# The transfers of the shift rows in two attention stages, moved from SyncE's queue to ScalarE's

## The chip, the cores and the metric

The kernel runs on one core of a Trainium2 chip, as one program. The metric is the device time of one execution in microseconds; a kernel's figure is the median of its runs.

## What is computed

The reference is a two-layer model on x of shape 8 x 512 x 256. Four blocks follow each other, each added to x: a cross attention over a context (16 heads of 16 columns), a block with causal self attention and a mixture of 8 experts of which each token uses 2, a second cross attention (one head of 256), and a gated feed-forward with integer weights. The change touches the two attentions with 16 heads:

```python
scores = jnp.einsum('bqhd,bkhd->bhqk', qh, kh)      # first: mask; second: causal
attn = jax.nn.softmax(scores, axis=-1)
ctx = jnp.einsum('bhqk,bkhd->bqhd', attn, vh)
```

## The kernel before

`build` (line 2454) runs the stages one after the other: t0 (projections of the first attention), a0 (`phase_attention`, not causal), t1, a1 (`phase_attention`, causal), t2, ex (experts), la (second cross attention and feed-forward). `phase_attention` (line 816) is the same function for a0 and a1.

It loops over 32 groups G, one for four heads of one batch entry. For each group TensorE computes the scores twice. In the first pass (`score`, line 1014) queries stand in the rows of PSUM, and VectorE takes the maximum of each row (`top`, line 1161, tile `a_nm`). In the second pass (`shifted`, line 1037, tile `a_psE`) keys stand in the rows and the maximum is already taken off: it enters the product as two more contraction rows, held in the query tile `Q6`. ScalarE takes the exponential (line 1153, tile `a_prob`, for some buffers named `wall`), and TensorE weighs the values with it (`weigh`, line 1049, tile `a_psO`). The first pass runs two groups ahead of the second (`LA = 2`).

The way of the maxima into `Q6` is what the change is about. ScalarE writes them as 16-bit parts (`part_high`, line 1132), TensorE turns them (`turn`, line 1065), and ScalarE copies the result from PSUM into the four rows of `nrow` (`shift_rows`, line 1125, the copy at line 1130). Then two transfers of 2 KB each carry these rows into `Q6` (line 957), on SyncE's queue. These are the shift rows. TensorE waits for them at the start of each group:

```python
for G in range(G_ALL):
    pe.wait_ge(nrow_in[G % 2], 32 * (G // 2 + 1))
    for j in range(U):
        shifted(G, j)
```

SyncE's program is a list in a fixed order (lines 972 to 997). In iteration G it sends the shift rows of group G + 1 (it waits for the copy first), then issues one load of heads (`heads.load`, line 180: four transfers, 384 KB together, and a mask row in a0). In a0 it then stores one prepared expert weight (`pair_store`, line 967, tile `s_ew`) and loads one raw weight for GpSimd (`raw_load`, line 960, tile `xall<-in_w`, 1 MB each), which GpSimd splits into two 16-bit parts beside the attention. The load of heads in iteration G is for the head block `G // 2 + 3`; its tile is one of four, and in even iterations SyncE first waits until the exponentials of group G - 1 are done (line 984). In a1 iterations 4 to 11 also load 256 KB of expert weights (line 993).

ScalarE's program goes through the exponentials of a group in order: 16 units in a0, 12 in a1 (`units`, line 874). `part_high` of the next group stands ahead of unit 3 (a1: 2), and the copy of the next group's rows ahead of unit 9 (a1: 8), line 1147. There are three buffers `a_psE`, so that the products for unit u + 3 wait for the exponential of unit u (line 1044).

Of the kernel before, what the change touches and what calls it, by code (L numbers as in the profile page):

```python
# [25 lines left out]
G_ALL = B * NG  # L26
# [137 lines left out]
KROWS = 3 * HD  # L164
EROWS = KROWS + 2
RT = 64
# [649 lines left out]
def phase_attention(nc, c, causal, scr, vall, oall, heads, extra, spare, prep, late_out):  # L816
# [4 lines left out]
    K6, Q6, ident, identh, idm, cmq, cmk = (heads.k, heads.q, heads.ident, heads.identh, heads.idm, heads.cmq,  # L821
                                            heads.cmk)
    nm = [c.sb(f"nm{s}", [P, TT, 2, 2]) for s in range(NM_BUF)]
    nparts = [c.sb(f"nparts{s}", [P, TT * 2, 2], F16) for s in range(2)]
    nrow = [c.sb(f"nrow{s}", [4, S], F16) for s in range(2)]
# [12 lines left out]
    nrow_in = [c.sem(f"nrow_in{s}") for s in range(2)]  # L838
# [14 lines left out]
    def prob_of(unit):  # L853
        return prob[unit % NP_BUF // 4][:, unit % 4]

    def slot(G):
        return (G // 2) % SLOTS
# [7 lines left out]
    def e_width(t):  # L865
        return S - t * P if causal else S
# [15 lines left out]
    def misc(k):  # L882
        return ("misc", k, 0)
# [15 lines left out]
    def banks(use):  # L899
        return 2 * (place[use] % 2)  # L900

    with nc.Block() as block:
# [45 lines left out]

        @block.sync
        def _(sp):  # L950
            def shift_rows(G):

                s, p0 = slot(G), (G % 2) * 2
                sp.wait_ge(nrow_ready, G + 1)
                for e in range(2):
                    at = e * RT + KROWS + 1
                    sp.dma_start(Q6[s][at:at + 1, p0:p0 + 2, :], nrow[G % 2][2 * e:2 * e + 2, :]
                                 ).then_inc(nrow_in[G % 2], 16)

            def raw_load(i):  # L960
                src, n, dst, scale, integer = prep[i]
                if i >= 2:
                    sp.wait_ge(pair_ready, i - 1)
                raw = raws[i % 2][:, 0:n].rearrange("p (c f) -> p c f", c=src.shape[1])
                sp.dma_start(raw.bitcast(I32) if integer else raw, src).then_inc(raw_in[i % 2], 16)

            def pair_store(i):
                src, n, dst, scale, integer = prep[i]
                sp.wait_ge(pair_ready, i + 1)
                sp.dma_start(dst, prepared[i % 2][:, :, 0:n]).then_inc(pair_out[i % 2], 16)  # L970

            shift_rows(0)
            if not causal:
                raw_load(0)
                raw_load(1)
            late = [(hb, e) for hb in range(FIRST_LOADS, SLOTS) for e in range(2)]
            for G in range(G_ALL):
                if G + 1 < G_ALL:
                    shift_rows(G + 1)
                if G < len(late):  # L980
                    heads.load(sp, *late[G], qk, mask)
                if G >= 2 and G // 2 + SLOTS - 1 < NHB:
                    if G % 2 == 0:
                        sp.wait_ge(p_ready, G * NU)
                    heads.load(sp, G // 2 + SLOTS - 1, G % 2, qk, mask)
                if not causal:
                    if 3 <= G < len(prep) + 3:
                        pair_store(G - 3)
                    if 2 <= G - 1 < len(prep):
                        raw_load(G - 1)  # L990
                elif 4 <= G < 12:
                    k, half, part = (G - 4) // 4, (G - 4) // 2 % 2, slice((G - 4) % 2 * 1024, (G - 4) % 2 * 1024 + 1024)
                    sp.dma_start(scr["ew_to"][:, 5, k, half, part], scr["ew"][5, k, :, half, part]
                                 ).then_inc(scr["ew_in"], 16)
            if not causal:
                for p in range(2):
                    sp.wait_ge(pair_out[p], 16 * ((len(prep) + 1 - p) // 2))
# [118 lines left out]
        @block.scalar  # L1116
        def _(act):
            def evacuate(G):

                act.wait_ge(pv_done, TT * (G + 1))  # L1120
                if G >= 2:
                    act.wait_ge(o_ps, G - 1)
                act.copy(oT[G % 2][:], psO[:]).then_inc(oT_ready, 1)

            def shift_rows(G):

                act.wait_ge(nT_ps, G + 1)
                if G >= 2:
                    act.wait_ge(nrow_in[G % 2], 32 * (G // 2))
                act.copy(nrow[G % 2][:], psSh[0:4, banks(misc(G - 1)) + 1, 0:S]).then_inc(nrow_ready, 1)  # L1130

            def part_high(G):

                act.wait_ge(s_free, (G + 1) * NPAIR)
                if G >= 2:
                    act.wait_ge(nT_ps, G - 1)
                act.mul(nparts[G % 2][:], nm[G % NM_BUF][:].rearrange("p t x i -> p (t x) i"), 1.0 / NSC
                        ).then_inc(nparts_ready, 1)

            part_high(0)  # L1140
            shift_rows(0)
            for G in range(G_ALL):
                for k, (t, members) in enumerate(units):
                    unit, w = G * NU + k, len(members) * e_width(t)
                    if k == (2 if causal else 3) and G + 1 < G_ALL:
                        part_high(G + 1)
                    if k == (8 if causal else 9) and G + 1 < G_ALL:
                        shift_rows(G + 1)
                    act.wait_ge(e_ps, G * U + t * GH + members[-1] + 1)
                    if unit >= NP_BUF:  # L1150
                        g, old = divmod(unit - NP_BUF, NU)
                        act.wait_ge(pv_done, TT * g + units[old][0] + 1)
                    act.activation(prob_of(unit)[:, 0:w], psE[unit % NE][:, 0:w], ACT.Exp, scale=ESC  # L1153
                                   ).then_inc(p_ready, 1)
                    if k == (5 if causal else 3) and G > 0:
                        evacuate(G - 1)
            evacuate(G_ALL - 1)
# [1411 lines left out]
```

## Time and profile before

| what | us |
|---|---|
| median of three runs | 1971.67 (1968.30 to 1974.73) |
| the profiled execution | 1969.85 |
| its span from the first to the last instruction | 1967.8 |
| TensorE busy in the span | 1731.6 (88%) |
| VectorE busy | 1277.2 (65%) |
| ScalarE busy | 1084.0 (55%) |
| GpSimd busy | 588.5 (30%) |
| mean granted clock of TensorE | 0.931 |

The profile is of one execution. Its span and the time of that execution differ by 2.05 us, which lie around the instructions. In the rows PE is TensorE and PEld its weight load, DVE is VectorE, ACT ScalarE, POOL GpSimd and SP SyncE; a q behind a name (SPq, ACTq) marks the instructions that issue transfers. L957 is line 957 of the kernel. An arrow reads "written from read"; the brackets at the end of a row give the idle time before it and what ended it.

### The profile page before, as it was taken

The numbers are of one execution on the slowest core, as the hardware profiler recorded it, in microseconds if no ns is written. First come the engines' busy times: TensorE is split into PE (matmuls) and PEld (weight loads), VectorE is DVE, ScalarE is ACT, GpSimd is POOL, SyncE is SP. The second block draws the span as 40 slices with busy tenths as digits, with TensorE's granted clock in tenths as the row PEclk, the third lists the DMA queues.
The fourth block names the chain that finished last, engine by engine and source line by source line (L and its number), as shares of the span: only waits on it lengthen the run. The fifth ranks groups of instructions, "written<-read, shape, count | busy, mean of one in ns | idle before, by whom it ended". The sixth has DMA issues, their size and how long they took to land. (4 is left out here: it accounts for less than half of the span.)

```text
span 1967.8 us, 40145 instructions
## 1 busy us (share of the span) xinstructions
PE 1731.6 (88%) x13889; PEld 1066.1 (54%) x13890; DVE 1277.2 (65%) x2266; ACT 1084.0 (55%) x2089; POOL 588.5 (30%) x492
## 2 busy tenths in 40 slices
PE   7979888899799799999698499999999648999997
PEld 4632222222376444444476388888888525655655
DVE  6768877899366677876477355455555346666763
ACT  5528777888554377777442144444444235556552
POOL 5534788850241133333257300000000132322000
PEclk9989989999999799999776599999999879999999
DMA  7732666530134122110613311111111232222000
GB/s 227 238 134 89 205 195 207 187 108 17 57 109 129 49 64 77 49 50 11 258 56 121 107 48 45 48 48 45 47 48 48 96 123 77 79 82 75 32 12 22
DMA packets 105411, 182.98 MB, mean 93 GB/s; under 512 B 16424, under 2 KB 78016, under 8 KB 101440
## 3 DMA queue, kind: packets, MB, share of 16 engines
q1 hardware_dynamic: 98560, 163.41, 25.4%
q0 software_dynamic: 6144, 16.79, 2.6%
q8 instruction: 80, 1.31, 0.3%
q10 hardware_dynamic: 576, 1.05, 0.1%
q14 instruction: 51, 0.42, 0.1%
HBM read 107.01 MB, written 69.74 MB: 90 GB/s over the span
## 5 line engine op out<-in xcount | busy, mean ns | idle before, releaser
L1173 DVE TENSOR_REDUCE a_nm<-a_psS 128x2 f32<-128x1024 f32 (+1 forms) x384 | 434.5, 1175 | 59.7 <-PE a_psS L1023 48.1
L1153 ACT ACTIVATE a_prob<-a_psE 128x512 f32<-128x512 f32 (+2 forms) x660 | 336.8, 562 | 105.9 <-PE a_psE L1045 102.6
L1045 PE MATMUL a_psE<-wall 50*128 50x512 f16 (+3 forms) x1024 | 284.6, 352 | 30.5 <-DMA wall<-a_nrow 18.4
L1023 PE MATMUL a_psS<-wall 49*128 49x512 f16 (+4 forms) x1024 | 269.2, 364 | 30.1 <-DVE a_nm L1173 13.2
L1785 ACT ACTIVATE rows<-ex_psH,ex_b 128x256 f32<-128x256 f32 x312 | 130.7, 470 | 216.4 <-PE ex_psH L1816 216.4
L1816 PE MATMUL ex_psH<-ex_xT,wall 128*128 128x256 f16 x1872 | 232.6, 275 | 7.0 <-issue 3.6
L1830 PE MATMUL ex_psY<-wall,ex_hl 128*128 x1872 | 229.8, 273 | 1.4 <-DVEq L1732 0.4
L1045 PEld LDWEIGHTS a_psE<-wall 50*128 50x128 f16 x1024 | 75.1, 95 | 268.2 <-ACT a_prob L1153 111.6
L1816 PEld LDWEIGHTS ex_psH<-ex_xT,wall 128*128 x1872 | 182.8, 98 | 34.0 <-issue 12.2
L1830 PEld LDWEIGHTS ex_psY<-wall,ex_hl 128*128 128x128 f16 x1872 | 179.3, 98 | 32.0 <-issue 10.9
L1743 DVE CAST ex_hl<-rows 128x512 f16<-128x512 f32 x156 | 66.7, 427 | 182.1 <-ACT rows L1785 180.3
L1061 PE MATMUL a_psO<-a_prob,wall 128*32 128x512 f32 (+3 forms) x1576 | 166.7, 510 | 2.6 <-ACT a_prob L1153 0.7
L1153 ACT ACTIVATE wall<-a_psE 128x512 f32<-128x512 f32 x236 | 130.2, 603 | 28.6 <-PE a_psE L1045 26.8
L2019 POOL MEMSET la_identh<- 128x128 f16 x1 | 0.2, 205 | 456.6 <-POOLq L2481 456.6
L915 POOL TENSOR_SCALAR_AFFINE_SELECT a_prob<-a_prob 128x512 f32<-128x512 f32 x112 | 73.5, 656 | 164.6 <-ACT a_prob L1153 164.4
L939 POOL TENSOR_SCALAR xall<-xall 128x2048 f32<-128x2048 f32 (+2 forms) x20 | 99.6, 4981 | 61.9 <-DMA xall<-in_w 61.4
L1023 PEld LDWEIGHTS a_psS<-wall 49*128 49x128 f16 (+1 forms) x1024 | 71.7, 95 | 82.9 <-DVE a_nm L1173 53.5
L1744 DVE TENSOR_TENSOR ex_hl<-rows,ex_hl 128x512 f16<-128x512 f32 x156 | 108.1, 693 | 5.4
L1169 DVE TENSOR_REDUCE a_nm<-a_psS 128x4 f32<-128x1024 f32 x64 | 61.2, 958 | 50.2 <-PE a_psS L1031 50.2
L1031 PE MATMUL a_psS<-wall 64*128 64x128 f16 x1024 | 83.2, 224 | 0.0
L2040 POOL TENSOR_TENSOR la_var<-la_mv,la_eps 128x4 f32<-128x4 f32 x16 | 3.2, 201 | 264.2 <-DVE la_mv L2070 264.2
L947 POOL TENSOR_TENSOR xall<-xall 128x2048 f16<-128x2048 f32 (+2 forms) x20 | 75.8, 3791 | 1.7
(278 smaller groups left out, 3061.2 us busy)
## 6 DMA issues: line engine op xcount, KB each, us to landing
s_qk<-wall SPq DMA_DIRECT2D x32, 512.0 KB, 3.2
wall<-s_qk SPq DMA_DIRECT2D x128, 128.0 KB
xall<-in_w SPq DMA_DIRECT2D x16, 1024.0 KB, 12.2
s_ew<-xall SPq DMA_DIRECT2D x16, 1024.0 KB, 9.2
wall<-s_ew SPq DMA_DIRECT2D x14, 1024.0 KB, 10.2
rows<-s_xs SPq DMA_DIRECT2D x39, 256.0 KB, 2.6
s_ys<-ex_yo SPq DMA_DIRECT2D x39, 256.0 KB, 2.2
t_xin<-in_x SPq DMA_DIRECT2D x16, 512.0 KB, 4.1
```

The lines of the kernel that those rows point to most:

```text
L939: pool.tensor_scalar(raw, raw, scale, None, ALU.mult).then_inc(prep_own, 1)
L947: pool.tensor_tensor(pair[:, LOW], raw, pair[:, HIGH], ALU.subtract).then_inc(pair_ready, 1)
L1023: last = pe.matmul(psS[:, bank, col:col + n], Q6[s][at:at + SROWS, pr, t * P:(t + 1) * P], K6[s][at:at + SROWS, pr, 0:n], start=True, stop ...
L1031: last = pe.matmul(psS[:, banks(use) + x, col + t * P:col + n], idm[at:at + RT, u + 1 - x, :], cmq[at:at + RT, u + 1 - x, :], start=False, ...
L1045: last = pe.matmul(psE[unit % NE][:, col:col + w], K6[s][at:at + EROWS, pr, t * P:(t + 1) * P], Q6[s][at:at + EROWS, pr, S - w:S], start=T ...
L1061: last = pe.matmul(psO[c4 * HP:(c4 + 1) * HP, S - w:S], vall[:, at:at + HP], prob_of(G * NU + k)[:, col:col + w], start=t == 0, stop=t == ...
L1153: act.activation(prob_of(unit)[:, 0:w], psE[unit % NE][:, 0:w], ACT.Exp, scale=ESC).then_inc(p_ready, 1)
L1173: dve.tensor_reduce(nm[G % NM_BUF][:, t, :, i], psS[:, at:at + 2, 0:n], axis=AX.X, op=ALU.max, negate=True).then_inc(s_free, 1)
L1744: dve.tensor_tensor(hl[q][:, 1, two, :], hf[:, two, :], hl[q][:, 0, two, :], ALU.subtract).then_inc(hl_ready, 1)
L1785: act.activation(hf[:, f, :], psH[f // 2][:, f % 2, :], ACT.Gelu_apprx_tanh, bias=b1[q][:, f:f + 1], scale=1.0 / (WSCALE * XSCALE)).then_i ...
L1816: last = pe.matmul(psH[f][:, j, :], ew_to[:, ds(e, 1), 0, wp, at:at + P].rearrange("p o f -> p (o f)"), xT[q][:, xp, d, :], start=n == 0, ...
L1830: last = pe.matmul(psY[t][:, 0:D], hl[q][:, hp, fc, t * P:(t + 1) * P], ew_to[:, ds(e, 1), 1, wp, fc * D:(fc + 1) * D].rearrange("p o d -> ...
```

## The change

SyncE no longer sends the shift rows. ScalarE sends them itself, with the same two transfers into the same place and the same semaphore, on ScalarE's own queue. It does so one unit after the copy: ahead of unit 10 in a0 and unit 9 in a1. Ahead of the transfers ScalarE waits for its own copy (`nrow_ready`). What else SyncE issues keeps its order.

```diff
         @block.sync
-            def shift_rows(G):
-                s, p0 = slot(G), (G % 2) * 2
-                sp.wait_ge(nrow_ready, G + 1)
-                for e in range(2):
-                    at = e * RT + KROWS + 1
-                    sp.dma_start(Q6[s][at:at + 1, p0:p0 + 2, :], nrow[G % 2][2 * e:2 * e + 2, :]
-                                 ).then_inc(nrow_in[G % 2], 16)
...
-            shift_rows(0)
             if not causal:
                 raw_load(0)
                 raw_load(1)
...
             for G in range(G_ALL):
-                if G + 1 < G_ALL:
-                    shift_rows(G + 1)
                 if G < len(late):
...
         @block.scalar
+            def send_rows(G):
+                s, p0 = slot(G), (G % 2) * 2
+                act.wait_ge(nrow_ready, G + 1)
+                for e in range(2):
+                    at = e * RT + KROWS + 1
+                    act.dma_start(Q6[s][at:at + 1, p0:p0 + 2, :], nrow[G % 2][2 * e:2 * e + 2, :]
+                                  ).then_inc(nrow_in[G % 2], 16)
...
             part_high(0)
             shift_rows(0)
+            send_rows(0)
             for G in range(G_ALL):
...
                     if k == (8 if causal else 9) and G + 1 < G_ALL:
                         shift_rows(G + 1)
+                    if k == (9 if causal else 10) and G + 1 < G_ALL:
+                        send_rows(G + 1)
                     act.wait_ge(e_ps, G * U + t * GH + members[-1] + 1)
```

## Rows read from the trace of the kernel before

**Rows 1.** Busy time by stretch: stretch, us, PE, PEld, DVE, ACT, POOL, granted clock, DMA share, GB/s.

```profile
189.41:200.24 10.83, 10.37 (x74) 2.76 (x75) 10.11 (x11) 9.43 (x20) 0.00 (x0) 1.00 0.58 193
200.24:407.94 207.70, 181.55 (x1226) 46.42 (x1227) 171.22 (x171) 161.65 (x324) 179.16 (x53) 0.94 0.61 194
249.15:264.05 14.90, 12.39 (x74) 2.87 (x75) 10.11 (x11) 9.53 (x20) 12.68 (x4) 0.77 0.65 198
692.03:700.44 8.41, 8.02 (x106) 4.09 (x104) 6.68 (x9) 6.61 (x15) 2.63 (x5) 1.00 0.16 51
```

**Rows 2.** The list of waits, 130 to 505 us: us, times, longest.

```profile
PE a_psE L1045 <- DMA wall<-a_nrow: 16.9, 11, 2.2
```

**Rows 3.** The list of waits of SyncE's queue, whole span.

```profile
SPq L957 <- ACT a_nrow L1130: 414.1, 64, 14.6
```

**Rows 4.** The timeline of SyncE's issues, 189 to 201 us: start, us, what.

```profile
190.67 2.17 SPq L189 DMA_DIRECT2D wall<-s_qk  x4
...
194.01 0.43 SPq L965 DMA_DIRECT2D xall<-in_w  x1
200.24 1.22 SPq L957 DMA_DIRECT2D wall<-a_nrow  x2
```

**Rows 5.** The timeline from 205.5 us, where GpSimd and TensorE go on.

```profile
205.78 5.37 POOL L939 TENSOR_SCALAR xall<-xall 128x2048 f32<-128x2048 f32 x1 [31.27 <-DMA xall<-in_w]
...
206.14 0.39 PE L1045 MATMUL a_psE<-wall 50*128 50x512 f16 x1 [1.60 <-DMA wall<-a_nrow]
```

**Rows 6.** The timeline of the first row of the second stage.

```profile
664.06 1.22 SPq L957 DMA_DIRECT2D wall<-a_nrow  x2
...
666.38 0.60 PE L1045 MATMUL a_psE<-wall 50*128 50x512 f16 x1 [1.15 <-DMA wall<-a_nrow]
```

**Rows 7.** Instructions on tile a_nrow: count, ns min/median/max, first and last start.

```profile
L957 SPq DMA_DIRECT2D wall<-a_nrow x128: 558/579/655, 145.0 to 928.2; - x128
```

**Rows 8.** The same view for the stores of zeros before the experts.

```profile
L1615 SPq DMA_DIRECT2D s_xs<-ex_hl x5: 332/338/375, 1095.0 to 1101.5; - x5
...
L1615 ACTq DMA_DIRECT2D s_xs<-ex_hl x4: 343/374/431, 1096.8 to 1101.3; - x4
```

**Rows 9.** The timeline of an undisturbed group of the first stage, units 9 to 14.

```profile
178.48 1.33 ACT L1153 ACTIVATE a_prob<-a_psE 128x512 f32<-128x512 f32 x2
...
178.59 1.21 SPq L957 DMA_DIRECT2D wall<-a_nrow  x2
...
180.53 2.06 ACT L1153 ACTIVATE a_prob<-a_psE 128x512 f32<-128x512 f32 x4 [0.72 <-PE a_psE L1045]
...
181.18 0.39 PE L1045 MATMUL a_psE<-wall 50*128 50x512 f16 x1 [0.25 <-ACT a_prob L1153]
...
182.72 0.59 PE L1045 MATMUL a_psE<-wall 50*128 50x512 f16 x2
```

**Rows 10.** DMA queues by share, 1097.9 to 1099.1 us (q1 SyncE's, q10 ScalarE's).

```profile
q10 hardware_dynamic: 108, 0.22, 50.1%
q1 hardware_dynamic: 107, 0.22, 49.7%
```

**Rows 11.** GpSimd's row scatters, landing in us: 996 to 1002, then 1095 to 1105.

```profile
DMA to landing us min/median/max: 2.4/2.4/2.8
...
DMA to landing us min/median/max: 2.5/3.7/4.3
```

**Rows 12.** The timeline of an undisturbed group of the second stage, units 8 to 11.

```profile
692.03 1.20 SPq L957 DMA_DIRECT2D wall<-a_nrow  x2
...
692.34 0.60 ACT L1153 ACTIVATE a_prob<-a_psE 128x512 f32<-128x512 f32 x1 [0.34 <-PE a_psE L1045]
...
693.66 0.87 ACT L1153 ACTIVATE a_prob<-a_psE 128x512 f32<-128x512 f32 x2 [0.72 <-PE a_psE L1045]
...
694.87 0.38 PE L1045 MATMUL a_psE<-wall 50*128 50x512 f16 x1
```

**Rows 13.** DMA in the second stage behind one load of heads, 695.2 to 700.2 us.

```profile
DMA packets 91, 0.30 MB, mean 61 GB/s; under 512 B 17, under 2 KB 17, under 8 KB 91
```

## The prediction

> **What bounds the kernel now.** I read the granted clock first, then the busy time by stretches, then the list of waits, then the timeline of single groups. The two attention stages run group after group (G = 0 to 31), and only they are touched. Where nothing disturbs it, a group of the first stage takes 10.83 us, with TensorE busy 10.37, VectorE 10.11 and ScalarE 9.43; a group of the second (causal) stage takes 8.41 us, with TensorE at 8.02 and ScalarE at 6.61 [rows 1]. So TensorE and VectorE set the pace, and ScalarE has 1.40 us of slack in the first stage and 1.80 in the second.
>
> Seventeen groups in the middle of the first stage are slower: 207.70 us instead of 17 x 10.83 = 184.1, an excess of **23.6 us** [rows 1]. The waits name the cause: TensorE waited 16.9 us for the transfer of the shift rows, 11 times [rows 2]. The other 6.7 us fit the clock: the group from 249.15 took 14.90 us at a mean granted clock of 0.77, while undisturbed groups had 1.00 (2.4 GHz); after such a stop TensorE runs for a while at 1.2 GHz.
>
> Why is the row late? Not because SyncE is busy: it waited 414.1 us for the copy of the row, 64 times, once for each row [rows 3]. It is late in the queue. SyncE issued a load of heads at 190.67, then the store of a prepared weight, and a raw weight load of 1 MB at 194.01, and the next row at 200.24, done issuing at 201.46 [rows 4]. GpSimd got the raw load only at 205.78, and TensorE got the row at 206.14, 4.7 us after its issue and right behind that load [rows 5]. On an idle queue a row issued at 664.06 let TensorE go on at 666.38, 2.32 us after the start of issue [rows 6]. So some 3.6 us of the delay are the bulk transfers ahead of the row in SyncE's queue.
>
> **The change part by part.** Removed from SyncE: 64 waits and 128 transfers, with two results. The row no longer stands behind the bulk, and SyncE's loads are no longer held until the row has gone. Added to ScalarE: the wait for its own copy, and two transfers a group, behind exponential unit 9 (first stage) or 8 (second).
>
> *The gain.* If the row lands in time in every group, the excess goes: -23.6 us. It cannot give more, as the undisturbed groups do not wait for the row.
>
> *Issue time.* SyncE needs 558 to 655 ns, median 579, for each transfer [rows 7]. ScalarE's only transfers here took 374 ns median against 338 for the same shape on SyncE [rows 8], a ratio of 1.11. So two cost ScalarE about 1.3 us (1.1 by the shortest row, 1.7 by twice 655 with the longest ratio, 431 to 332).
>
> *First stage, ScalarE.* The copy ends where SyncE starts, at 178.59; unit 9 has started at 178.48, so the row can leave at the same moment as now [rows 9]. Behind the two transfers stands unit 10, whose pair with unit 9 ran from 178.48 for 1.33 us. It moves from about 179.2 to 179.95, if unit 9 keeps running while the transfers are issued. Behind it ScalarE now waits 0.72 us for TensorE until 180.53, and that takes up the 0.75 us. What is late next is TensorE's product at 181.18, which already waits 0.25 us for ScalarE: I take 0.1 us a group, 31 groups, **+3 us**. The lower bound is 0; the upper is 0.4 a group, +12, if the transfers start only when unit 9 has ended (179.08 + 1.3 = 180.4, unit 10 until 181.0, the next unit 0.4 late).
>
> *First stage, landing.* Without traffic: 178.59 + 2.32 + 0.13 (slower issue) = 181.04, and the next group starts at 182.72: 1.7 us spare. In traffic, no row of this trace shows a small transfer of one hardware queue beside bulk on the other. Two rows come near. Where ScalarE and SyncE both stored zeros, their queues got 50.1% and 49.7% of the DMA time: neither stood behind the other [rows 10]. And GpSimd's row scatters, on a third queue, landed after 2.4 us alone and after 3.7 us (at most 4.3) in that same traffic [rows 11]. So I take +1.3 us, between 0 and 1.9, which fits into the spare 1.7 but not always: **+3 us** over the 17 groups (0, to 23.6 when the row is as late as now).
>
> The Trainium skill, DMA: Bandwidth & Descriptors, section "Issuing engines are not separate DMA queues", speaks against the change: transfers run on the same 16 DMA engines whoever issues them, and spreading them saves only issue time. The equal shares of rows 10 agree with the first half; by the second half the gain would be 0, the first rival below.
>
> *Second stage, landing.* Here the row has little spare. SyncE issues it at 692.03; ScalarE must first start unit 8, at 692.34, because that exponential waits for TensorE [rows 12]. The row then lands at about 692.34 + 2.32 + 0.13 = 694.79, and TensorE wants it at 694.87: it just fits. But SyncE's loads also move. In even groups SyncE waits until the group before is done, then issues the loads of this group and the next at once; until now each followed its row. One load moves data for 5 us and more at some 60 GB/s [rows 13], two for 10, so the row of an even group (G = 2 to 24, 12 of them) leaves in the middle of that. With half of the 1.3 us I take 0.5 us of stall each: **+6 us** (0, to 15 with 1.3). ScalarE's own 1.3 us lies in the 0.72 us for which it waits until 693.66 and in unit 8's 0.60: nothing.
>
> *Weights.* The raw loads and stores also run earlier. GpSimd and the queue set their pace, and the attention never waits for them. Heads are loaded about four groups before their scores, so SyncE can fall behind by three groups without harm: 0.
>
> Sum: -23.6 + 3 + 3 + 6 = **-11.6 us**. The profiled execution took 1969.85 us, so it would become 1958.3; the median of the runs is 1.8 us above it, so I forecast **1960** for 1971.67. About 0.3%, 5.9 us, is what a measurement of this kernel tells from no change.
>
> **The rivals.**
> *The row stays late* (0.20). The DMA engines that carry it are full of bulk, and the row is told as landed only when they get to it, whatever its queue. For it: GpSimd's scatters are 1.3 us later in traffic that is short. Against it: the equal shares. Say a third of the gain, 8 us, is left, and ScalarE and the second stage cost 3 us each: 1971.7 - 8 + 3 + 3 = **1970**. The same page, section "Queues, rings and completion order", says that the increment lands only after every earlier write of that DMA engine, across its queues: that is this mechanism.
>
> *The issue blocks ScalarE* (0.08, slower). Place: behind unit 9 or 8. If exponentials and transfers don't overlap, the first stage pays the 12 us of above. In the second the row leaves when unit 8 ends, at 692.94, lands at 695.4, and TensorE stands 0.5 us in 31 groups: 16. With the other 3: 1971.7 - 23.6 + 12 + 16 + 3 = **1979**. It decides from (23.6 + 5.9) / 62 = 0.48 us a group. Against it: in the second stage ScalarE is idle there.
>
> *The burst of loads holds up the row* (0.06, slower). If in the second stage the row waits out one whole 128 KB transfer of the load, some 2 us at 60 GB/s, 12 groups lose 24, and the first stage gains little for the same reason (-8 + 3): **1991**. Against it: the equal shares again.
>
> *It does not do what it says* (0.04). If the second transfer or the copy were late rather than the queue, nothing moves: **1972**. Against it: SyncE was always there waiting.
>
> **How the numbers follow.** The forecast case has 0.62 and its own range is 1947 to 1966: all prices 0 gives 1948, and 6 us more price than I take ends the gain that can be told. The first and fourth rivals make "same", 0.24; the second and third "slower", 0.14. The range for 8 in 10 is **1947 to 1977**: it takes in no change and leaves out the slower rivals and a little of each end.
>
> **What the profile after would show.** Right: transfers of the rows on ScalarE's queue; TensorE's 16.9 us wait for them in the first stage down to a few; the stretch of 17 groups near 11 us each, at a clock of 1.00; a few us of that wait newly in the second stage, in every other group. Wrong: groups of 12 us still, or undisturbed groups of the first stage above 11.1, or of the second above 8.7.

## The result, and the profile after

The kernel got slower: 2032.75 us (median of 4 runs, 2022.84 to 2037.82) against 1970.56 for the kernel before beside it, ratio 1.031 [1.026, 1.035]. The forecast was 1960, and the range ended at 1977. The profiled execution took 2022.84 us, the shortest of the four; its span is 2021.1, 53.3 longer than before. (The size of a step is read from this execution, so it sums to 53 and not to 62.)

Where did the 53.3 us come from? The busy time by stretches of the kernel after (stretch, us, then busy time and count of PE, PEld, DVE, ACT, POOL, granted clock, DMA share, GB/s), from the first row of a stage to its last, then single stretches:

```profile
145.52:510.50 364.98, 318.06 (x2195) 79.98 (x2199) 306.19 (x304) 291.03 (x582) 210.24 (x63) 0.97 0.40 129
671.01:987.85 316.84, 265.98 (x3163) 137.79 (x3163) 203.45 (x242) 203.86 (x461) 80.15 (x122) 0.90 0.13 39
...
488.85:499.68 10.83, 10.37 (x74) 2.68 (x75) 10.11 (x11) 9.42 (x20) 0.00 (x0) 1.00 0.00 0
206.41:410.76 204.35, 173.12 (x1226) 43.82 (x1227) 170.51 (x171) 162.52 (x324) 177.40 (x53) 0.99 0.61 197
701.33:714.39 13.06, 10.14 (x108) 5.54 (x104) 6.77 (x9) 6.72 (x16) 2.64 (x4) 0.74 0.08 32
714.39:722.80 8.41, 8.03 (x108) 4.10 (x104) 6.69 (x9) 6.61 (x16) 2.64 (x4) 1.00 0.21 52
```

The same view of the kernel before, for the two whole stages:

```profile
145.01:505.38 360.37, 325.14 (x2195) 83.86 (x2199) 307.36 (x304) 289.61 (x582) 214.97 (x63) 0.95 0.43 138
664.06:927.64 263.58, 249.92 (x3163) 127.25 (x3163) 202.29 (x242) 202.83 (x461) 80.13 (x122) 0.97 0.16 49
```

The second stage is 53.3 us longer and the first 4.6; the rest of the program is 4.6 shorter. Groups that nothing disturbs still take 10.83 and 8.41 us, as before [rows 1]: ScalarE's new work costs them nothing. The seventeen groups in the middle of the first stage take 204.35 us where they took 207.70: of the excess of 23.6 us, 3.4 went. What the first stage lost it lost outside them, 8.0 us: its first row landed 6.0 us after the start of its issue and those for G = 3, 23 and 25 after 5.5 to 6.0, where all four had taken 2.2 to 2.3. In the second stage it takes 12.1 to 13.7 us from one row to the next behind the rows of G = 3, 5 and so on to 25, twelve times.

The list of waits of TensorE after, once for 145 to 511 us and once for 671 to 988 us (us, times, longest):

```profile
PE a_psE L1033 <- DMA wall<-a_nrow: 28.1, 20, 2.7
...
PE a_psE L1033 <- DMA wall<-a_nrow: 38.4, 13, 4.1
```

Before, it was 16.9 us in the first stage [rows 2] and 1.2 in the second. So the second stage waits 37.2 us more, and its 3163 matmuls, the same number, take 16.1 us more busy time, at a mean clock of 0.90 against 0.97: together 53.3, the whole of it. After a stop of some 3 us TensorE runs for a while at the lower of its two levels (1.2 GHz): in the stretch of 13.06 us, at 0.74 as a whole, the clock record has 0.50 from 706.29 to 713.11. Behind each of the twelve late rows there is such a stretch; before, there was none between 678 and 928 us.

Why are the rows late? The timeline after, of the second stage around one late row (start, us, what):

```profile
696.04 4.38 SPq L189 DMA_DIRECT2D wall<-s_qk  x8
...
700.41 0.58 ACT L1118 COPY a_nrow<-a_psS 4x512 f16<-4x512 f16 x1
...
701.33 1.17 ACTq L1126 DMA_DIRECT2D wall<-a_nrow  x2
...
706.69 0.60 PE L1033 MATMUL a_psE<-wall 50*128 50x512 f16 x1 [2.69 <-DMA wall<-a_nrow]
```

ScalarE sends the row as planned, 0.34 us after its copy. But SyncE, no longer held by that row, put two loads of heads (8 transfers) ahead of it, from 696.04 on. The row is there 5.3 us after the start of its issue, not 2.3. In the next group no load is under way, and it takes 2.2 us again. So it goes on through the stage: twelve such rows and the first one. (The first row of either stage now has loads ahead of it that stood behind it before: it landed after 6.0 and 5.2 us, where it took 2.3.) What held SyncE before was the wait for the copy of the row, 414.1 us [rows 3]; after, the waits of SyncE's queue read:

```profile
SPq L189 <- ACT a_prob L1153: 323.8, 20, 35.0
...
SPq L189 <- ACT wall L1153: 46.2, 4, 16.6
```

In the second stage it now waits only for the exponentials, in even iterations, and issues two iterations' work in one go. What the DMA engines did while the row of 701.33 waited is in the DMA view of 701 to 707 us (40 slices in tenths of all engines' time, GB/s, then queues: packets, MB, share):

```profile
DMA  5830011111111111141111111111110111111110
GB/s 164 300 82 0 0 55 55 55 55 55 55 55 55 55 55 55 55 109 55 55 55 55 55 55 55 55 55 55 41 55 27 55 61 61 55 55 55 55 55 27
...
q1 hardware_dynamic: 107, 0.35, 15.7%
q8 instruction: 1, 0.02, 1.0%
q10 hardware_dynamic: 8, 0.00, 0.2%
```

The engines as a whole are nearly idle, and the row waits all the same. Slices of 1 tenth at 55 GB/s are two or so of sixteen engines, busy without a break. The packet records say the same: after the first half microsecond q1 runs two streams of 4 KB packets, 0.16 us each, back to back, and the row's first packet on q10 comes 3.96 us after its issue, where it comes 1.2 us after it in an undisturbed group. When it comes, it takes its place inside these two streams: one stream's packet of 705.13 ends at 705.29, the row's takes 0.05 us there, and the stream goes on at 705.34; the other does the same at 705.32 and 705.36. A load's doubled halves (32 rows made from 16, `to_broadcast([2, ...])` in `load`) thus run on two engines, and the row goes over the same two (the records name no engine, but the times fit no other way), behind part of their bulk: the streams last until 709.2.

The Trainium skill, DMA: Bandwidth & Descriptors, section "Why a DMA increments its semaphore by 16 and not by 1", has the rule for this: the number of engines is the largest up to 16 that divides the slowest dimension, of those longer than 1, on both sides, and on SyncE's and ScalarE's queues the lowest-numbered engines are taken. By it a doubled half, whose outermost dimension is 2, uses two engines, and so does a row transfer, the same two. The two streams of 55 GB/s, with the row's packets inside them, agree.

### The profile page after: what moved, and what is told of

It reads as the page before. It is cut to its first block and busy times, and to the rows that moved or that the text cites. A ratio compares the mean times of both kernels' runs of the same rounds, so it can differ in the third digit from the quotient of the medians.

```text
span 2021.1 us, 40145 instructions
## 1 busy us (share of the span) xinstructions
PE 1738.3 (86%) x13889; PEld 1069.3 (53%) x13890; DVE 1277.1 (63%) x2266; ACT 1086.3 (54%) x2089; POOL 588.4 (29%) x492
## 5 line engine op out<-in xcount | busy, mean ns | idle before, releaser
L1033 PE MATMUL a_psE<-wall 50*128 50x512 f16 (+3 forms) x1024 | 294.3, 361 | 78.2 <-DMA wall<-a_nrow 66.9
L1049 PE MATMUL a_psO<-a_prob,wall 128*32 128x512 f32 (+3 forms) x1576 | 172.8, 529 | 1.9 <-ACT a_prob L1153 0.7
L939 POOL TENSOR_SCALAR xall<-xall 128x2048 f32<-128x2048 f32 (+2 forms) x20 | 99.6, 4981 | 53.7 <-DMA xall<-in_w 53.3
L1011 PEld LDWEIGHTS a_psS<-wall 49*128 49x128 f16 (+1 forms) x1024 | 72.6, 96 | 75.0 <-DVE a_nm L1173 53.3
L1019 PE MATMUL a_psS<-wall 64*128 64x128 f16 x1024 | 93.2, 236 | 0.0
L1019 PEld LDWEIGHTS a_psS<-wall 64*128 64x128 f16 x1024 | 67.9, 105 | 17.7 <-issue 6.8
```

The source lines that it names most:

```text
L939: pool.tensor_scalar(raw, raw, scale, None, ALU.mult).then_inc(prep_own, 1)
L1011: last = pe.matmul(psS[:, bank, col:col + n], Q6[s][at:at + SROWS, pr, t * P:(t + 1) * P], K6[s][at:at + SROWS, pr, 0:n], start=True, stop ...
L1019: last = pe.matmul(psS[:, banks(use) + x, col + t * P:col + n], idm[at:at + RT, u + 1 - x, :], cmq[at:at + RT, u + 1 - x, :], start=False, ...
L1033: last = pe.matmul(psE[unit % NE][:, col:col + w], K6[s][at:at + EROWS, pr, t * P:(t + 1) * P], Q6[s][at:at + EROWS, pr, S - w:S], start=T ...
L1049: last = pe.matmul(psO[c4 * HP:(c4 + 1) * HP, S - w:S], vall[:, at:at + HP], prob_of(G * NU + k)[:, col:col + w], start=t == 0, stop=t == ...
```

## The experiments

Theory A: a row waits for the bulk that is ahead of it on its DMA engines, whoever issued either; SyncE's loads, no longer behind the row, are now ahead of it. Theory B: ScalarE's queue, or its time, is the cost. (The expectations of single runs split these into A1, A2 and so on; theory C is in e1 and e2 any other difference between the programs, and in e11 ScalarE's time for the issue.) Stage times below go from the issue of a stage's first row to that of its last, in the profiled execution (before: 360.4 and 263.6; after: 365.0 and 316.8).

| kernel | median us | ratio to before | first | second |
|---|---|---|---|---|
| e1: ScalarE sends in the second stage only | 2030.24 | 1.031 [1.025, 1.036] | 360.4 | 324.5 |
| e2: ScalarE sends in the first only | 1988.67 | 1.010 [1.006, 1.013] | 371.5 | 265.8 |
| e3: loads held until the row has landed | 2004.87 | 1.016 [1.012, 1.021] | 366.7 | 284.3 |
| e4: one load in each iteration | 2009.09 | 1.018 [1.014, 1.023] | 367.8 | 297.6 |
| e5: after, loads spread | 1984.03 | 1.007 [1.005, 1.009] | 367.3 | 266.4 |
| e6: before, loads spread | 1952.79 | 0.991 [0.989, 0.994] | 339.8 | 263.0 |
| e7: after, half the bytes per packet | 2045.19 | 1.039 [1.034, 1.043] | 370.4 | 322.7 |
| e8: after, raw loads left out | 2037.22 | 1.034 [1.029, 1.038] | 364.4 | 326.4 |
| e9: after, spread and held | 1955.60 | 0.993 [0.991, 0.996] | 345.1 | 262.9 |
| e10: e6, weights shifted | 1951.22 | 0.992 [0.990, 0.995] | 342.5 | 263.6 |
| e11: e8, loads spread | 1957.59 | 0.994 [0.991, 0.998] | 337.9 | 269.8 |

**Each stage alone (e1, e2).** The condition `causal` (e2: `not causal`) stands ahead of `send_rows`, and its opposite ahead of SyncE's old `shift_rows`:

```diff
+                if not (causal) and G + 1 < G_ALL:
+                    shift_rows(G + 1)
...
-                    if k == (9 if causal else 10) and G + 1 < G_ALL:
+                    if (causal) and k == (9 if causal else 10) and G + 1 < G_ALL:
                         send_rows(G + 1)
```

> ScalarE sends the rows in the second stage only; the first stage is that of before. Theory A (the cost lies in the second stage, where in every second group a row leaves into two loads of heads): the second stage runs 317 us from its first row to its last, as after the change, against 264 before, and the kernel takes 1970.6 + 53 = 2024 (2018 to 2030). Theory B (the first stage is harmed as well, and what it gains in the middle it loses at its start): 2024 less 4.6, the amount by which the first stage was longer after the change, and the ends of the two cannot be told apart by this run alone. Theory C (the traces of the two programs differ for another reason than the rows, such as the place of the code or the DMA queues' set-up): the second stage stays near 264 and the time near 1971.

> ScalarE sends the rows in the first stage only; the second is that of before. Theory A: the second stage takes 264 us again, row to row; the first stage takes about 365 as after the change, against 360: the time is 1970.6 + 5 = 1976 (1969 to 1980). My forecast of the first stage alone (the excess of 23.6 us goes, 6 us of price): 1953; the trace of after already speaks against it, as its groups in the middle still took 12.0 us. Theory C: 2033 less what the second stage's own code is worth, near 2030.

The second stage alone costs 59 us and the first 18. Together that is 77, more than the 62 of both; the runs of one kernel differ by up to 20 us here, and the second stage, the same program in each, took 316.8 us after the change, 324.5 in e1 and 326.4 in e8. The place is as theory A says; the sizes came out above the expectations (2030.24 and 1988.67 against at most 2030 and 1980), which were taken from the shortest of the four runs after. Theory C falls: each stage changes with its own rows, and the other by some 2 us (265.8 against 263.6).

**SyncE held (e3), or paced (e4).**

```diff
             for G in range(G_ALL):
+                if G + 1 < G_ALL:
+                    sp.wait_ge(nrow_in[(G + 1) % 2], 32 * ((G + 1) // 2 + 1))
                 if G < len(late):
```

```diff
-                    if G % 2 == 0:
-                        sp.wait_ge(p_ready, G * NU)
+                    sp.wait_ge(p_ready, G * NU)
```

> The changed kernel, with one wait more: SyncE starts the loads of an iteration only when the next group's row has landed. Theory A (the row waits for bulk that lies ahead of it in the DMA engines): no load of heads can be ahead of the row any more; the second stage is back at 8.41 us a group, 264 us; in the first stage only the 1 MB raw loads of the iteration before are ahead of it, so it stays between 349 and 365; together 1960 to 1976. Theory B (ScalarE's queue is slower by itself, or ScalarE loses time by issuing): the hold changes nothing for the better, the row still takes 5 us, and the loads come later: 2030 or above.

> The changed kernel, in which SyncE waits in every iteration, not only in even ones, until the exponentials of the group before are done: one load at the start of each group instead of two at the start of every second one. One load moves for some 5 us, and the row leaves 6 to 7 us after a group's start in both stages. Theory A (two loads at once are what the row stands behind): the second stage's rows land 2.2 to 2.7 us after their issue in every group, 8.4 to 8.7 us a group, 264 to 272 us, and the kernel takes 1970 to 1985. Theory A' (one load is enough to hold the row): every group of the second stage with a load is slow, 24 instead of 12, and the time is 2033 + 30 or more. Theory B (a cost of ScalarE's queue that has nothing to do with loads): 2033, no change.

Both fell between the theories' numbers. Against B: they gave back 28 and 24 of the 62 us without a change to ScalarE's program. But the expectation of e3 held a mistake, that no load could then be ahead of a row. The timeline of e3:

```profile
738.24 1.17 ACTq L1128 DMA_DIRECT2D wall<-a_nrow  x2
...
742.18 2.04 SPq L189 DMA_DIRECT2D wall<-s_qk  x4
...
748.04 1.20 ACTq L1128 DMA_DIRECT2D wall<-a_nrow  x2
...
753.29 0.61 PE L1035 MATMUL a_psE<-wall 50*128 50x512 f16 x1 [2.57 <-DMA wall<-a_nrow]
```

The load released by one row is still moving when the next leaves 5.86 us behind it, and that row lands late and releases its own load late. Before, a load left 1.25 us behind the start of the row's issue (725.67 and 726.92), so 7.16 us ahead of the next row, which landed after 3.0. Of the orders that were run with the doubled halves, the old one, row and then load in one queue, is the best time for a load. In e4 single loads also met the rows: 16 rows of the second stage needed over 3 us.

**The loads spread (e5 on the kernel after, e6 on the kernel before).** A doubled half goes as two transfers of 16 rows instead of one of 32; the bytes are the same, SyncE issues six transfers a load, not four, and the counts that are waited for follow (not shown).

```diff
-                if hi - lo > HD:
-                    run = run.unsqueeze(0).to_broadcast([2, HD, GH * S])
-                sp.dma_start(tile[at + lo:at + hi].rearrange("p h n -> p (h n)"), run).then_inc(self.in_[s], 16)
+                for r in range(lo, hi, HD):
+                    sp.dma_start(tile[at + r:at + r + HD].rearrange("p h n -> p (h n)"), run
+                                 ).then_inc(self.in_[s], 16)
```

> The changed kernel, in which each half of a head load that fills two blocks of 16 rows is issued as two transfers of 16 rows, not as one of 32: six transfers of 64 KB a load instead of four, with the same bytes. After the change the DMA engines were busy to 15.7% in the stretch in which a row of the second stage waited, moving some 55 GB/s, so a load runs on a few engines only. If the 64 KB transfers spread over all engines, they go at the rates seen elsewhere (190 to 400 GB/s), and two loads (768 KB) are through in 2 to 4 us instead of 10. Theory A1 (the row waits behind the few engines' streams of the doubled halves, in both stages): the second stage is back at 264 to 270 us, the first falls to 340 to 350, and the kernel takes 1950 to 1965, faster than both. Theory A2 (in the first stage the row waits behind the 1 MB transfers of the weights, and only in the second behind the loads): second stage 264 to 270, first 360 to 370: 1972 to 1985. Theory B (any bulk of SyncE's queue beside it delays a row of ScalarE's, whatever its form): no better than 2030.

> The same spreading on the kernel before, so rows on SyncE's queue. Theory A1: the loads ahead of the row in SyncE's queue are through sooner, the excess of 23.6 us in the middle of the first stage goes, the second stage stays at 264: 1945 to 1955. Theory A2: the row stands behind the 1 MB raw load as before, and the load of heads was not what held it: 1965 to 1975.

The DMA view of e5, 695 to 712 us, with two loads (twelve transfers of 64 KB) from 696 on:

```profile
DMA  0000266656442633740100000000000000000000
GB/s 0 0 0 0 58 135 125 145 154 145 164 154 96 212 87 87 222 72 0 43 0 0 0 0 0 0 0 0 0 0 0 19 0 0 0 0 0 5 0 5
```

Two loads (0.79 MB) are through in about 6 us, some 130 GB/s; after the change their packets ran from 697.0 to 709.2, 12 us at 65. Rows of the second stage land after 2.2 to 3.3 us, and the stage is back at 266.4. There ScalarE's queue, its wait and its issue are as in the kernel after: for the second stage theory B falls. In the first stage every second row (for the odd groups G = 5 to 21, right behind SyncE's burst of two iterations) still needs 6 to 7 us, 7.5 to 9.3 us after the issue of a raw load that left 0.9 to 2.1 us ahead of it, as theory A2 has it. The time, 1984, is within its 1972 to 1985.

In e6 the forecast's gain is there, with the rows on SyncE's queue. The middle of its first stage by the busy time view:

```profile
200.67:387.77 187.10, 174.77 (x1226) 46.47 (x1227) 171.33 (x171) 160.70 (x324) 178.78 (x53) 1.00 0.68 216
```

187.10 us for 207.70: 20.6 of the 23.6 us of excess went with the streams of the doubled halves. The landing of the 1 MB raw loads hints how (DMA issues, 196 to 405 us, KB each, median us to landing), first the kernel before:

```profile
s_ew<-xall SPq DMA_DIRECT2D x15, 1024.0 KB, 9.2
xall<-in_w SPq DMA_DIRECT2D x13, 1024.0 KB, 12.2
```

and e6:

```profile
s_ew<-xall SPq DMA_DIRECT2D x15, 1024.0 KB, 5.0
xall<-in_w SPq DMA_DIRECT2D x13, 1024.0 KB, 7.8
```

The reading that fits: a raw load is spread over all engines and has landed when the last of them is done, so it waited for the few that were still moving the doubled halves, and the row waited for both.

**What a row waits for: packets or time (e7).**

```diff
                     run = run.unsqueeze(0).to_broadcast([2, HD, GH * S])
+                    for c in range(2):
+                        sp.dma_start(tile[at + lo:at + hi, 2 * c:2 * c + 2].rearrange("p h n -> p (h n)"),
+                                     run[:, :, c * 2 * S:(c + 1) * 2 * S]).then_inc(self.in_[s], 16)
+                    continue
```

> The changed kernel, in which each doubled half is split by columns: two transfers of 32 rows with half the bytes in a row, so twice as many packets of half the size, still in the same few streams. If the row waits until a fixed number of packets that are ahead of it is through, its wait halves, from about 3.2 us over an idle landing to 1.6, and the second stage loses some 25 us instead of 53: 1995 to 2010. If it waits for a time or for bytes, nothing changes: 2025 to 2040. If the split makes the streams spread, it goes as in the run with six transfers.

Not a count of packets: with packets of half the size the rows of the odd groups of the second stage land 5.9 us after their issue on the mean, against 5.5 after the change. The packet records say how much goes ahead. An undisturbed row has its first packet 1.2 us after its issue. In the eight late rows that meet nothing but two loads, 32 to 34 packets of 4 KB pass from then until it comes, in e7 62 to 65 of 2 KB beside a few wide ones: some 130 KB either way, as much as one doubled half. Whether it is the bytes or their time (2.7 us) that is fixed stays open. In e7's timeline:

```profile
706.04 1.21 ACTq L1130 DMA_DIRECT2D wall<-a_nrow  x2
...
711.90 0.60 PE L1037 MATMUL a_psE<-wall 50*128 50x512 f16 x1 [3.19 <-DMA wall<-a_nrow]
```

The stage is 322.7 us, so nothing is gained (2045.19 is above the expected 2025 to 2040). The split did not spread the streams either: its halves still have the outermost dimension of 2, and their packets, 0.08 us each, run in two streams again.

**The weights' raw loads left out (e8), and that with spread loads (e11).**

```diff
-                pool.wait_ge(raw_in[i % 2], 16 * (i // 2 + 1))
+                pool.wait_ge(raw_in[i % 2], 16)
...
-                    if 2 <= G - 1 < len(prep):
-                        raw_load(G - 1)
```

> The changed kernel without the raw weight loads of the first stage from the third on: 17 transfers of 1 MB and one or two smaller ones are left out, GpSimd works on the same two buffers again, with other factors, and its stores stay. The prepared weights are thus not those of the reference. Theory A1 (the streams of the head loads delay the row in the first stage): the rows still land 5 us after their issue in the first stage, every second group at least, and the stage takes 355 to 365; the time is 2020 to 2033. Theory A2 (the 1 MB transfers delay it): the groups of the first stage fall to 10.83 in all but those in which two loads start together, 340 to 352 us for the stage; the time is 2005 to 2020. The second stage is as after the change in both.

> The changed kernel with spread loads and without the raw loads of the first stage from the third on (GpSimd works on two buffers again and again, its stores stay). Theory A (streams of doubled halves and 1 MB transfers together are all that delays ScalarE's rows; ScalarE's own time for the issue costs nothing): nearly every row of the first stage lands within 3 us, the stage takes 337 to 343 us and the second 264 to 267, 1954 to 1962. Theory C (ScalarE's time for the issue costs the groups something too): groups above 10.83 us even with rows that land in time, 345 or more.

e8 splits the rows of the first stage cleanly. Its timeline, one row of each kind (217.15 is the issue of a row that landed in time):

```profile
216.46 0.56 ACT L1116 COPY a_nrow<-a_psS 4x512 f16<-4x512 f16 x1
217.15 1.19 ACTq L1124 DMA_DIRECT2D wall<-a_nrow  x2
227.29 0.56 ACT L1116 COPY a_nrow<-a_psS 4x512 f16<-4x512 f16 x1
227.88 1.17 ACTq L1124 DMA_DIRECT2D wall<-a_nrow  x2
233.84 0.10 PEld L1031 LDWEIGHTS a_psE<-wall 50*128 50x128 f16 x1 [1.97 <-DMA wall<-a_nrow]
```

Every even row behind the first lands after 2.2 us now (after the change those of the middle needed about 5), every odd one behind two loads (G = 3 to 25) after 5.2 to 6.3. So A1 and A2 each have half of the rows. The time did not fall, though: 2037.22 is above the ranges of both. In the profiled executions the second stage, which the edit does not touch, took 9.6 us more than after the change, and the first gained 0.6: seventeen groups took 206.62 us, 2.3 more than after the change. They waited less for the rows (15.7 us, 9 times, against 21.3, 16 times), but the same matmuls were busy for 182.54 us at a mean clock of 0.94, against 173.12 at 0.99. Here fewer and longer stops (1.7 us on the mean) cost as much as many short ones (1.3). With the loads spread too (e11) the stage takes 337.9 us, 1.1 over one whose groups behind the second all take 10.83, with ScalarE sending every row: its issue costs nothing that can be seen, and theory C falls. Fewer rows were in time than expected (eight of the first stage took 4.0 to 5.2 us), but that is late by little more than the spare time of [rows 9]. In the second stage, where the rows have little spare time, four took 3.1 to 4.2 us, and it took 269.8, above the expected 264 to 267.

**The same order on either queue (e9).** Spread loads, and the hold of e3, on the kernel after.

> The changed kernel, so rows on ScalarE's queue, with the spread loads and with the hold (SyncE starts the bulk of an iteration only when the next group's row has landed). Theory A (what counts is which bulk is ahead of the row on the DMA engines at the moment of its issue, not whose queue it is in): this is the order of the kernel with spread loads and SyncE's rows, with the bulk about 1 us later, so nearly its time: first stage 338 to 348 us, second 263 to 266, 1952 to 1962. Theory B (in traffic ScalarE's queue is at a disadvantage against SyncE's): first stage 355 or more, 1970 or above.

1955.60, within theory A's range. Both e6 and e9 still have late rows in the middle of the first stage, each behind a raw load, and they can be laid side by side. e6, rows on SyncE's queue:

```profile
305.84 0.43 SPq L965 DMA_DIRECT2D xall<-in_w  x1
...
308.94 1.21 SPq L957 DMA_DIRECT2D wall<-a_nrow  x2
...
313.59 0.39 PE L1045 MATMUL a_psE<-wall 50*128 50x512 f16 x1 [0.35 <-DMA wall<-a_nrow]
```

e9, rows on ScalarE's:

```profile
301.37 0.46 SPq L956 DMA_DIRECT2D xall<-in_w  x1
...
304.08 1.17 ACTq L1128 DMA_DIRECT2D wall<-a_nrow  x2
...
309.05 0.39 PE L1035 MATMUL a_psE<-wall 50*128 50x512 f16 x1 [0.74 <-DMA wall<-a_nrow]
```

TensorE has the row 7.75 us after the issue of the raw load there, and 7.68 here. Over all rows that landed 2.9 us or more after their issue behind a 1 MB raw load (six in e6, thirteen in e9) the landing is 7.3 to 8.4 us after the raw load's issue on SyncE's queue and 7.1 to 8.3 on ScalarE's, whether the row left 2.2 us behind it or 4.6. Behind a raw load the queue that a row is in makes no difference; the bulk that is ahead of it does.

The Trainium skill, DMA: Bandwidth & Descriptors, section "Issuing engines are not separate DMA queues", says that transfers run on the same 16 DMA engines and interleave, whoever issues them, and section "Queues, rings and completion order" that the increment comes after all earlier writes of that DMA engine across queues. The two lines agree with both. The packet records weigh them: in these two rows the first packet comes 3.3 us (e6) and 4.0 us (e9) after the issue, against 1.2 undisturbed, and from the last packet's start to the landing it takes 1.3 and 0.8 us, against some 0.35. So most of the delay is the data's own wait, and the smaller part lies behind it.

**The last three microseconds (e10).** In e6 SyncE's stores and raw loads slide, since GpSimd needs 11.4 us for a weight and a group takes 10.83. e10 leaves one iteration out at the eleventh weight:

```diff
+                        if G == i + 3 + (i >= 10):
+                            pair_store(i)
...
+                        if G == i + 1 + (i >= 10):
+                            raw_load(i)
```

> The kernel before with spread loads (rows on SyncE's queue), in which the stores and raw loads of the weights from the eleventh on go one iteration later. In the run without that shift SyncE's store waited for GpSimd, which needs some 11.4 us for a weight where a group takes 10.83: the store and the 1 MB raw load behind it were issued at 260.0 (5.2 us behind the row of their iteration), 271.1, 282.5 and so on to 328.3 (8.4 us behind), and the rows from the fifteenth to the twenty-first landed 4.1 to 5.7 us after their issue. Theory A: one iteration later SyncE no longer waits for GpSimd there, the raw load leaves at least 5 us ahead of the next row, all rows land within 3 us, the first stage takes 336.8 to 338 instead of 339.8, and the time is 1949 to 1952. Theory B (those rows are late for another reason): 339 or more, 1953.

The time is within theory A's range, but its step missed: the first stage took 342.5, not 337. One late row alone cost 4.5 us. The timeline of e10:

```profile
306.62 5.36 POOL L939 TENSOR_SCALAR xall<-xall 128x2048 f32<-128x2048 f32 x1 [12.16 <-DMA xall<-in_w]
...
318.13 0.35 SPq L970 DMA_DIRECT2D s_ew<-xall  x1
318.53 0.43 SPq L965 DMA_DIRECT2D xall<-in_w  x1
...
319.79 1.30 SPq L957 DMA_DIRECT2D wall<-a_nrow  x2
...
326.58 0.60 PE L1047 MATMUL a_psE<-wall 50*128 50x512 f16 x1 [2.49 <-DMA wall<-a_nrow]
```

The shifted raw load stood behind a store that still waited for GpSimd; GpSimd then idled 12.16 us, the next store waited for it until 318.13, and the raw load left 1.3 us ahead of a row, which TensorE had 8.05 us after that load's issue. The reason for the late rows holds, and the edit did not remove it. In time e10 and e6 are the same. Four versions lie under the kernel before, by 0.6 to 0.9%; of those that compute the whole model, e6 has the smallest edit, in `load`, and beats the two kernels by 0.9% and 3.9%.

## Why the prediction was wrong

1. **What bounds the kernel, and the late row: right in part.** The row was late because of bulk ahead of it, and SyncE was free; with spread loads e6 got 20.6 of the excess of 23.6 us, and e11, without the raw loads too, 22.4 in its seventeen groups. But "late in the queue" was the wrong word: it is late on the DMA engines. The other queue gave back 3.4 us.
2. **The step that failed: "First stage, landing" and "Second stage, landing".** Both took their price from the scatters, +1.3 us (0 to 1.9) [rows 11], and from the equal shares of two queues [rows 10]. In [rows 10] the two shares add up to 99.8% of all sixteen engines: both queues carried stores of the same 256 KB, spread over all of them and issued in turn. Here bulk was already ahead on the two engines that carry the row. The real price was about 3 us of landing. So +3 us for the first stage was 20.2 (excess 204.35 - 184.1), and +6 for the second was 53.3: twelve rows and the first of the stage at 4.1 us each, 2.9 of waiting and 1.2 of lower clock.
3. **SyncE's freedom is the loss.** "SyncE's loads are no longer held until the row has gone" stood there as a result of the change, with a price in the second stage alone. The wait for the copy set the time of the loads, right behind a row; e3, which starts them when the row has landed, some 1 us later, is worse. The burst in even groups was seen, counted right (12) and priced too low. That loads now also go ahead of the first row of either stage, and of G = 3, 23 and 25 in the first, was not seen.
4. **Issue time, first stage, +3 us: 0.** The groups without traffic stayed at 10.83, and e11 is at 337.9 us. ScalarE's issues took 566 ns median here, not the 1.11 times SyncE's 579 that I had taken [rows 7, 8]; and the exponential goes on beside them. That ScalarE's slack in the second stage takes it up held: 8.41. **Weights: 0** is not shown either way: nothing speaks against it, and the rest of the program varies between these kernels (1033 to 1045 us behind the second stage) for reasons that no run separates.
5. **The rivals.** "The burst of loads holds up the row" (0.06) is what happened, with the place and the sign right and the price less than half: 24 us against 53, since a row waited 2.9 us and not 2, and the clock fell in the same groups. Its condition, that a row waits out as much as one whole 128 KB transfer, is what the packets of e7's section show. "The row stays late" (0.20) is what happened in the middle of the first stage. The two are one mechanism, bulk ahead on the engines that carry the row, and should have had one chance: I gave the first 0.20 as harmless and the second 0.06. The number to have looked at was in the rows: 61 GB/s behind a load of heads [rows 13], where 194 moved in the first stage [rows 1], could have pointed to transfers that run on a few engines.

## What to carry to other kernels

A small, urgent transfer was not freed by another engine's queue here. Ask which bulk is ahead of it on its DMA engines at the moment of its issue, and put the bulk behind it in time. A wait that looks like a mere hold on a queue may be what keeps its bulk out of the way; before removing it, write down when each transfer behind it will then start, and what meets it. And where a transfer moves far less per microsecond than others do while the DMA engines are mostly idle, look at its shape first: sixteen rows at a time instead of a doubled thirty-two were worth more here (20.6 us of the first stage) than the other queue gave (3.4).

## What was not expected of the hardware

SyncE's issues were held up while its own queue held much bulk. In the first stage after the change the second of two loads took SyncE 6.92 us to issue, against 2.08 for the first; the timeline after:

```profile
225.68 2.08 SPq L189 DMA_DIRECT2D wall<-s_qk  x4
...
228.95 0.43 SPq L956 DMA_DIRECT2D xall<-in_w  x1
229.42 6.92 SPq L189 DMA_DIRECT2D wall<-s_qk  x4
```

A single issue took up to 5.15 us there, while ScalarE, with nothing ahead in its own queue, issued its rows in 0.57 and 0.60 at the same time (232.38): the queue did matter for the issuer's time, though not for the landing. And the granted clock made a wait dearer than itself: in the second stage 37.2 us of waiting brought 16.1 us of slower matmuls along.
